# Routed experts on tiles of 128 sorted tokens in place of dense experts

### Which function is being tuned?

```python
x = x + L1_xattn(layernorm(x), ctx, ...)
xf = layernorm(x)                                       # 1024 x 256
scores = sigmoid(xf @ gate_w.T)                         # 1024 x 16
topv, topi = top_k(scores, 2)
topv = topv / topv.sum(axis=-1, keepdims=True)
dw = zeros((T, E)).at[arange(T)[:, None], topi].add(topv)
y = mlp(xf, sw1, sw2, sw3)                              # mlp: (silu(x @ w1.T) * (x @ w3.T)) @ w2.T
for e in range(16):
    y = y + mlp(xf, w1[e], w2[e], w3[e]) * dw[:, e]
x = x + y
```

### What was edited?

The routed experts are no longer computed for every token. All eight blocks are normalised and gated first. VectorE then finds each token's two experts by reductions and comparisons, TensorE counts with matrices of ones how many earlier tokens chose the same expert, and from these each token gets two rows of a table `xs` in device memory, with a region of 1024 rows for each expert. GpSimd scatters the normalised tokens there with 16 indirect DMAs. `xs` is cleared beforehand by 16 copies of 1 MB and one of 128 KB from a tensor of zeros in device memory, issued by SyncE after the first loads of attention. A table tells for each of 31 tiles (the most that 2048 choices and 16 experts can fill, 2048 / 128 + 15) its expert and its first row. The shared expert is computed in 16 units (two halves for each block) and the routed ones in 31 units: SyncE reads a row number into a register and loads the tile, TensorE reads the expert's number into a register and addresses the weights by it. Results are stored to `ye` tile by tile, and when all are stored, 16 indirect DMAs gather two rows for each token, which VectorE multiplies by the gate's weights and adds.

```diff
+        xs = nc.dram_tensor("xs", [NE * REGION + P, D], F32).ap()
+        zeros = nc.dram_tensor("zeros", [REGION, D], F32).ap()
+        ye = nc.dram_tensor("ye", [MAXT * P, D], F32).ap()
...
+            def clear(e):
+                sp.dma_start(xs[e * REGION:(e + 1) * REGION].rearrange("(q r) d -> q (r d)", q=P),
+                             zeros.rearrange("(q r) d -> q (r d)", q=P)).then_inc(sem["zero_copied"], 16)
+            sp.wait_ge(sem["zero_copied"], 16)
+            for e in range(NE):
+                clear(e)
+            sp.dma_start(xs[NE * REGION:NE * REGION + P], zeros[0:P]).then_inc(sem["zero_copied"], 16)
...
+            sp.dma_start(x_all[:, 0:NB - 1], x_v[:, 0:NB - 1]).then_inc(sem["x_all_loaded"], 16)
+            def load_rows(i):
+                if i >= 4:
+                    sp.wait_ge(sem["rT_mm"], i - 3)
+                row = sp.value_load(tile_i[0:1, 1, i:i + 1], min_val=0, max_val=NE * REGION)
+                sp.dma_start(xt[:, i % 4], xs[bass.ds(row, P)]).then_inc(rows_loaded[i % 4], 16)
+            def store_rows(i):
+                sp.wait_ge(sem["y_done2"], NB + i + 1)
+                sp.dma_start(ye[i * P:(i + 1) * P], ys[:, i % 4]).then_inc(y_stored[i % 4], 16)
+            sp.wait_ge(sem["table_done"], 1)
+            sp.wait_ge(sem["zero_copied"], 16 * (NE + 2))
+            sp.wait_ge(sem["x_scattered"], 16 * 2 * NB)
+            for i in range(3):
+                load_rows(i)
+            for i in range(MAXT):
+                if i + 3 < MAXT:
+                    load_rows(i + 3)
+                store_rows(i)
...
+            def scatter(b, i):
+                pool.indirect_dma_start(xs[:], bass.IndirectOffsetOnAxis(ap=where_i[:, i, b:b + 1].bitcast(U32), axis=0), mn[:, b], None,
+                                        bounds_check=NE * REGION + P - 1).then_inc(sem["x_scattered"], 16)
+            def gather(b, i):
+                pool.indirect_dma_start(yg[:, b, i], None, ye[:], bass.IndirectOffsetOnAxis(ap=where_i[:, 2 + i, b:b + 1].bitcast(U32), axis=0),
+                                        bounds_check=MAXT * P - 1).then_inc(gathered[b // 2], 16)
...
+            load_up(2, 1)
+            routing_tables()
+            divide(NB * UN - 1, 1)
+            power(ers[:, 0:NB - 1], evr[:, 0:NB - 1], NB - 1, sem["e_var"], 1, sem["e_rstd"])
+            pool.wait_ge(sem["r_mm"], NB * UN)
+            for j in range(2):
+                load_down(j)
+            power(ers[:, NB - 1:NB], evr[:, NB - 1:NB], 1, sem["e_var"], 2, sem["e_rstd"])
+            for k in range(KB):
+                load_up(0, k)
+            pool.wait_ge(sem["zero_copied"], 16 * (NE + 2))
+            pool.wait_ge(sem["slots_done"], 1)
+            for b in range(NB - 1):
+                for i in range(2):
+                    scatter(b, i)
             for k in range(KB):
                 load_up(1, k)
...
+            pool.wait_ge(sem["slots_done"], 2)
+            for i in range(2):
+                scatter(NB - 1, i)
+            pool.wait_ge(sem["places_done"], 1)
+            for q in range(4):
+                pool.wait_ge(y_stored[q], 16 * ((MAXT - 1 - q) // 4 + 1))
+            for b in range(NB):
+                for i in range(2):
+                    gather(b, i)
...
+            def transpose_rows(i):
+                pe.wait_ge(rows_loaded[i % 4], 16 * (i // 4 + 1))
+                after(pe, sem["rT_lo"], i - 1)
+                for k in range(KB):
+                    mm = pe.transpose(pX[i % 2][:, k * P:(k + 1) * P], xt[:, i % 4, k * P:(k + 1) * P], ident[:])
+                mm.then_inc(sem["rT_mm"], 1)
+            def up(u, e):
+                i, b = u - SHARED, u // 2
+                if i < 0:
                     pe.wait_ge(sem["mT_lo"], b + 1)
...
+                    hi, lo = mTh[:, b], mTl[:, b]
+                else:
+                    pe.wait_ge(sem["rT_lo"], i + 1)
+                    hi, lo = xTh[:, i % 2], xTl[:, i % 2]
+                after(pe, sem["h_done"], u - 1)
+                if u == 0:
+                    pe.wait_ge(sem["g_exp"], 2)
+                if u == 1:
+                    pe.wait_ge(sem["slots_done"], 2)
+                    pe.wait_ge(sem["table_done"], 1)
+                for j, (k, w) in enumerate([(k, w) for k in range(KB) for w in (hi, lo)]):
+                    mm = pe.matmul(pU[u % 2][:, 0:2 * IE].rearrange("p (a i) -> p a i", a=2), w[:, k], w13[:, k, :, e],
+                                   start=(j == 0), stop=(j == 2 * KB - 1))
+                mm.then_inc(sem["up_mm"], 1)
+            def transpose_h(u):
+                pe.wait_ge(sem["h_done"], u + 1)
+                after(pe, sem["hT_lo"], u - 1)
+                for j in range(2):
+                    mm = pe.transpose(pH[u % 2][0:HB, j * P:(j + 1) * P], hh[:, u % 2, j * HB:(j + 1) * HB], ident[:])
                 mm.then_inc(sem["hT_mm"], 1)
...
+            def down(u, e):
+                shared = u < SHARED
+                v = u // 2 if shared else NB + u - SHARED
+                first, last = (not shared or u % 2 == 0), (not shared or u % 2 == 1)
+                if first:
+                    after(pe, sem["y_done2"], v - 1)
+                pe.wait_ge(sem["hT_lo"], u + 1)
+                for j, (r, h) in enumerate([(r, h) for r in range(2) for h in (hTh, hTl)]):
+                    mm = pe.matmul(pY[v % 2][:, 0:D], h[0:HB, u % 2, r], w2e[0:HB, r, e], start=(first and j == 0), stop=(last and j == 3))
                 mm.then_inc(sem["down_mm"], 1)
...
             for s in range(UN + 3):
                 slot((NB - 1) * UN + s, s, NB - 1, False, True)
...
+            pe.wait_ge(sem["qn_done"], NB * UN)
+            pe.wait_ge(sem["kn_done"], NB * UN)
+            pe.wait_ge(sem["v_saved"], NB * UN)
+            pe.wait_ge(sem["kT_saved"], NB * UN)
+            pe.wait_ge(sem["g_loaded"], 16)
+            for b in range(NB):
+                transpose_batch(b)
+                if b >= 1:
+                    gate(b - 1)
+                if b == NB - 1:
+                    rank_first()
+            gate(NB - 1)
+            rank_last()
+            pe.wait_ge(sem["x3_done"], NB)
+            pe.wait_ge(up_loaded[2], 16 * KB)
+            pe.wait_ge(sem["mT_lo"], NB)
+            expert = [None] * 3
+            for u in range(SHARED + MAXT + 2):
+                if u == 2:
+                    pe.wait_ge(sem["down_loaded"], 32)
+                if SHARED - 1 <= u < SHARED - 1 + MAXT:
+                    transpose_rows(u - SHARED + 1)
+                if u == SHARED:
+                    for g in range(2):
+                        pe.wait_ge(up_loaded[g], 16 * KB)
+                if u < SHARED + MAXT:
+                    e = u % 3
+                    expert[e] = expert_of(u)
+                    if u >= SHARED:
+                        expert[e] = pe.value_load(tile_i[0:1, 0, u - SHARED:u - SHARED + 1], min_val=0, max_val=NE - 1)
+                    up(u, expert[e])
+                if 1 <= u < SHARED + MAXT + 1:
+                    transpose_h(u - 1)
+                if u >= 2:
+                    down(u - 2, expert[(u - 2) % 3])
...
+            def greatest_of(src, m, pick, a):
+                n = a.stop - a.start
+                then(V.tensor_reduce(tops[:, m, a], src[:, a], AX, ALU.max))
+                then(V.tensor_tensor(eq[:, a], src[:, a], over_experts(tops[:, m, a], n), ALU.is_equal))
+                then(V.tensor_tensor(cd[:, a], eq[:, a], over_batches(prefer[:], n), ALU.mult))
+                then(V.tensor_reduce(tops[:, m + 1, a], cd[:, a], AX, ALU.max))
+                then(V.tensor_tensor(pick[:, a], cd[:, a], over_experts(tops[:, m + 1, a], n), ALU.is_equal))
...
+            def tile_table():
+                n = MAXT
+                many = lambda v: v.unsqueeze(1).to_broadcast([P, n, NE])
+                then(V.tensor_tensor(before[:, 0], numbers[:, 0:n].unsqueeze(2).to_broadcast([P, n, NE]), many(ends), ALU.is_ge))
+                then(V.tensor_reduce(tile_f[:, 0, 0:n], before[:, 0], AX, ALU.add))
+                then(V.tensor_tensor(before[:, 1], before[:, 0], many(tiles), ALU.mult))
+                then(V.tensor_reduce(tile_f[:, 1, 0:n], before[:, 1], AX, ALU.add))
+                then(V.tensor_tensor(tile_f[:, 2, 0:n], numbers[:, 0:n], tile_f[:, 1, 0:n], ALU.subtract))
+                then(V.tensor_scalar(tile_f[:, 1, 0:n], tile_f[:, 0, 0:n], float(REGION), None, ALU.mult))
+                then(V.scalar_tensor_tensor(tile_f[:, 3, 0:n], tile_f[:, 2, 0:n], float(P), tile_f[:, 1, 0:n], ALU.mult, ALU.add))
+                V.tensor_scalar(tile_i[:, 1, 0:n], tile_f[:, 3, 0:n], float(NE * REGION), None, ALU.min)
+                V.tensor_scalar(tile_i[:, 0, 0:n], tile_f[:, 0, 0:n], float(NE - 1), None, ALU.min).then_inc(sem["table_done"], 1)
...
+            def hidden(u):
+                dve.wait_ge(sem["silu_done"], u + 1)
+                after(dve, sem["hT_mm"], u - 1)
```

(260 more changed lines are left out.)

364 lines of the change are left out of this document (141 added, 223 removed).

### Where does the old version spend its time?

One profiled execution on the slowest core, in us unless ns is written; L12 is line 12 of the kernel. 1 busy time (PEld: TensorE's weight loads), 2 busy tenths in 40 slices (PEclk: granted clock), 3 DMA queues, 4 the chain that ended last, 5 costly groups with the idle time before them and its releaser, 6 DMA issues.

```text
span 763.6 us, 14783 instructions
## 1 busy us (share of the span) xinstructions
PE 654.1 (86%) x4208; PEld 581.2 (76%) x4208; DVE 626.3 (82%) x1608; ACT 495.4 (65%) x1959; POOL 315.2 (41%) x339
## 2 busy tenths in 40 slices
PE   3581605479999999999999999999987999999998
PEld 2360404368888888888888888888876999999997
DVE  3799898549999999999999999999987676667764
ACT  1535327268878788787888787888873555555553
POOL 1567465435645545546456455455455000000000
PEclk9886755679999999999999999999999999999999
DMA  8152033200000000000000000000019700000000
GB/s 276 41 194 83 27 104 118 76 6 2 8 15 8 8 21 0 7 21 7 5 16 7 14 7 7 21 0 8 15 33 351 192 9 8 7 7 7 7 8 8
DMA packets 25060, 33.54 MB, mean 44 GB/s; under 512 B 1872, under 2 KB 19904, under 8 KB 24768
## 3 DMA queue, kind: packets, MB, share of 16 engines
q1 hardware_dynamic: 20048, 23.37, 9.6%
q0 software_dynamic: 4976, 9.75, 5.6%
HBM read 25.10 MB, written 3.15 MB: 37 GB/s over the span
## 4 chain that ended last, share of the span: by engine, by line
PE 49%; DVE 33%; issue 7%; POOL 6%; ACT 2%; DMA 1%; SPq 1%; DVEq 0%; ACTq 0%
PE bank L742 12%; PE bank L762 7%; DVE ym L1288 5%; POOL small L327 4%; PE bank L683 4%; PE bank L624 4%; PE bank L672 4%; PE bank L657 4%; PE bank L650 3%; PE bank L751 3%; PE bank L636 3%; DVE yb L1290 3%; DVE yb L1280 2%; PE bank L640 2%; DVE ym L1289 2%
## 5 line engine op out<-in xcount | busy, mean ns | idle before, releaser
L327 POOL TENSOR_TENSOR small<-small,nhalf 128x2 f32<-128x2 f32 (+3 forms) x159 | 129.1, 823 | 265.3 <-DVE small L1361 134.0
L436 POOL TENSOR_TENSOR prob<-prob,small 128x512 f32<-128x512 f32 x64 | 67.8, 1060 | 96.6 <-DVE small L1274 96.6
L954 ACT ACTIVATE prob<-bank,small 128x128 f32<-128x128 f32 x256 | 90.8, 368 | 13.4 <-DVE small L1270 13.0
L742 PE MATMUL bank<-w,mTh 128*128 128x352 f32 x288 | 92.7, 324 | 0.0
L742 PE MATMUL bank<-w,mTl 128*128 128x352 f32 x288 | 92.5, 323 | 0.0
L1400 DVE SCALAR_TENSOR_TENSOR hh<-sil,dw,bank 128x176 f32<-128x176 f32 x144 | 50.8, 395 | 34.6 <-ACT sil L1008 29.0
L945 ACT ACTIVATE qkT<-bank,small 128x512 f32<-128x512 f32 x64 | 49.9, 779 | 39.8 <-PE bank L650 39.6
L930 ACT ACTIVATE qn<-bank 128x128 f32<-128x128 f32 x256 | 67.2, 286 | 9.9 <-PE bank L624 9.9
L683 PE MATMUL bank<-wp_hi,zq 128*128 128x256 f32 x256 | 69.6, 305 | 4.1 <-DVE zq L1292 2.2
L650 PEld LDWEIGHTS bank<-ident,qn 128*128 128x128 f32 x384 | 41.8, 142 | 37.8 <-DVE qn L1260 30.3
L657 PE MATMUL bank<-qkT 128*128 128x128 f32 x512 | 67.6, 275 | 1.3 <-ACT qkT L947 1.3
(11 more groups left out here) (182 smaller groups left out, 1915.4 us busy)
## 6 DMA issues: line engine op xcount, KB each, us to landing
w<-w13T POOLq DMA_DIRECT2D x6, 1056.0 KB, 8.7
stage<-w_all SPq DMA_DIRECT2D x12, 512.0 KB, 3.7
stage<-wprojT SPq DMA_DIRECT2D x8, 512.0 KB, 3.5
w2s<-w2T POOLq DMA_DIRECT2D x6, 384.0 KB, 8.6
wkvx<-w_kvxT SPq DMA_DIRECT2D x1, 2048.0 KB, 8.3
x_tok<-x SPq DMA_DIRECT2D x1, 1024.0 KB, 5.6
ctx_all<-ctxT SPq DMA_DIRECT2D x1, 1024.0 KB, 7.8
out<-x_tok SPq DMA_DIRECT2D x2, 512.0 KB, 3.1
```

What stands on the lines that cost most here:

```text
L327: pool.tensor_tensor(dst, src, nhalf[:, 0:n], ALU.pow).then_inc(done, 1)
L742: mm = pe.matmul(o[(p + par) % 2][:, 0:PW], xs[:, par, k], w13[:, k, ab, p], start=(i == 0), stop=(i == 2 * KB - 1))
L954: mm = copy(prob[:, h], pS[:, h * P:(h + 1) * P], ACT.Exp, scale=SCALE, bias=nmx[:, s % 2, h:h + 1], accum_out=rsum[:, s % 2, h:h + 1])
```

### How fast was the old version?

| | |
|---|---|
| time, median of 3 runs | 765.42 us (762.13 to 765.95) |
| span of the profiled execution | 763.6 us |
| TensorE busy (matmul) | 654.1 us, 86% |
| VectorE busy | 626.3 us, 82% |
| ScalarE busy | 495.4 us, 65% |
| GpSimd busy | 315.2 us, 41% |
| first expert matmul starts (timeline) | 583.9 us |
| TensorE busy in 590 to 755 us (stretches) | 165.0 of 165 us |
| VectorE busy in 650 to 700 us | 34.9 of 50 us |
| ScalarE busy in 650 to 700 us | 27.4 of 50 us |
| mean granted TensorE clock | 0.940; 1.00 from 590 us on |

### What happened to the run time?

The edit cost 15.6% of the run time.

The changed kernel took 883.33 us (median of 4 runs, 880.83 to 889.17), the kernel before 765.68 us (762.13 to 766.02). The ratio is 1.1564, with a 95% interval of 1.1527 to 1.16: about 118 us slower.

The account below looks back on a forecast made before the run. TensorE set the pace of the removed stage; four pieces in a row replace it: 592 + 29 + 3 + 26 + 71 + 27 = 748 us, with the 9 us stall 757 us, range 733 to 787 us.

Parts of the forecast that it names:

- the price of a routed tile: In the routed stage: 2.3 us per tile, VectorE's 1.6 us plus waits and register read; 71 us for 31 tiles.
- restarting TensorE after the tables: Between the tables and the shared units: 3 us for restarting TensorE.
- The tables: After attention: norm, gate, picks and tables, some sixty VectorE instructions waiting for each other, about 29 us, TensorE nearly idle.
- Attention: Before the tables: attention was to end near 592 us, the first term of the sum.
- The shared expert: After the tables: 16 shared units at 1.6 us each, 26 us, plus 3 us for restarting TensorE.
- Gathers and last stores: At the end: 16 gathers at 1.2 us each, 19 us; with latencies, combination and store 27 us.
- The clearing copies: During attention: 17 MB queued at about 145 us, 64 us at 262 GB/s, ahead of batch 1's context tile.
- the strongest way to a slower end: Clearing copies at only some 200 GB/s: 85 us long, stall about 28 us, kernel about 776 us; slower had chance 0.39.
- the stall that did not come: In attention: batch 1's context tile waits behind the clearing copies until 209 us, about 9 us, paid once.

Follow-up runs that it names:

- the three kernels of the experiments: Changed kernel with loads six tiles ahead of stores (737.69 us), with loads four ahead (783.13 us), or with the expert's number constant (872.51 us).

### Why was the prediction wrong?

The measured outcome, 883.33 us in place of the 757 predicted, has one main cause: SyncE issues the load of routed tile i + 4 behind the store of tile i, so each load starts only when a result is there, and TensorE wants its rows at once. Nearly all of the 31 tiles then run in a closed loop of 7.35 us: TensorE waited for a load 27 times. With the loads issued six tiles ahead in place of three, and nothing else changed, a tile took 1.75 us and the kernel 737.69 us, which is 0.9651 (0.9623 to 0.9679) of the time before. With that order mended the change is a gain of about 3.5%.

**The step that failed** is the price of a routed tile. The prediction took VectorE's four instructions of about 0.4 us, held them to be more than the matmuls, added 0.7 us for waits and for the register that TensorE reads, and put 2.3 us on a tile, 71 us on all; no load of the tile's rows stands in that price. Measured from the first transposes at 638.1 us to the last copy out at 849.2 us, it was 211 us. The price of the work was, if anything, too high: with the loads six tiles ahead a tile took 1.75 us. VectorE's four instructions came to the 1.6 us that were put on them (0.425, 0.338, 0.421 and 0.410), but TensorE was the fuller engine, busy 43.09 us of 45 against VectorE's 35.10. What was missing is that busy times set the pace only if every engine's inputs come early enough. The diff showed that they could not: in SyncE's loop the load of tile i + 3 comes first, then the wait for result i, then the load of tile i + 4; and TensorE's loop reaches the result of tile i in the step just before it asks for the rows of tile i + 4. The lead of three tiles that the loop seems to have is used up by the three steps of the pipeline. Following one tile from load to store, and asking what the next load waits for, would have shown a load of about 2 us in a row with the matmuls, for each tile.

**The clock** made it worse, as a consequence. TensorE waits half of each loop, its granted clock fell to 0.51 (near the lower level, 1.2 of 2.4 GHz), and the matmuls of one loop took 3.53 us (0.69, 1.54, 0.43 and 0.87), where with the loads ahead, at a granted clock of 1.00, TensorE was busy 1.72 us for a tile. By these two numbers the clock is some 1.8 us of the 5.6 that a tile cost too much, by estimate; the other 3.8 are the load (2.07 us), the copy out, the issue of the store and the reading of the row number ahead of it. The prediction had allowed 3 us for restarting TensorE after the tables and nothing for the routed tiles.

**The tables** were sized well: 29 us in the prediction, 30.0 us in the trace (from the last row of attention at 583.0 us to the finished table at 613.0). Attention ended at 583.0 us and not at 592. Of these 9 us, 3 were in the estimate, since in the kernel before the last row came at 588.9 us. Another 5 were there when attention's first tile of the context was asked for, at 136.2 us against 141.1 before; the three kernels of the experiments, whose program is the same up to there, had 138.1, 140.1 and 140.8 us, so this time spreads by 4.6 us where the program is the same, and no effect of the change is shown in it. What makes it differ is open.

**The shared expert** with TensorE's restart was put at 29 us. From the table to the first rows on TensorE it was 25.1 us: the up matmuls of 15 of its 16 units were done by 634.6 us, and then TensorE waited 3.5 us for the first rows. They could be loaded only when all 16 scatters had landed, and the scatters, which are in none of the prediction's terms, ran beside the shared units from 607.3 us on. The last one landed at 635.0 us, 6.7 us after its issue, behind two weight loads of 1056 KB in the same queue; scatters shortly ahead of these took 2.4 to 3.2 us.

**Gathers and last stores** were put at 27 us and took 30. An indirect DMA kept GpSimd busy for about 1.0 us with 0.3 us between two, 1.3 us in place of the 1.2 that were estimated.

**The clearing copies** were expected to hold attention up by 9 us, and the strongest way to a slower end was that they hold it up by 28 us. Neither happened: they took 54.0 us where 64 were put on them, and were done 1.4 us before the queue was needed, so the slower end came from elsewhere. That what is issued behind them has to wait was right: a load of 128 KB, issued 25.5 us after the first copy, landed 28.8 us after its own issue. The Trainium skill ("DMA: Bandwidth & Descriptors", "Two DMAs through the same engine are not ordered") has descriptors of one queue of one DMA engine start in order; that wait agrees with it.

Put together from the trace, the end at 879.1 us is 583.0 for attention, 30.0 for the tables, 25.1 to the first rows, 211.1 for the routed tiles and 29.9 for the rest. Against the terms that were predicted (592, 29, 29, 71 and 27) that is -9.0, +1.0, -3.9, +140.1 and +2.9 us, and -9 us for the stall that did not come: 757 + 122.1 = 879.1. Only the routed tiles are far off. In the kernel with the loads six tiles ahead the routed tiles took 61.2 us and the execution ended at 736.4 us, 21 us below the predicted time; 9 of these are the stall and 10 the tiles.

### What carries over to other kernels?

When one engine's program both loads inputs and stores results, its order sets how far the loads can run ahead: write down for each load which wait stands in front of it, and in which step of the consumer its data is wanted. A lead counted in buffers is worth only what is left after the depth of the consumer's pipeline. When no engine is full in a profile, look for a closed loop in the chain of waits, and try the order of issue first: here it was worth 146 us (883.33 to 737.69).

### What did the runs show of the hardware?

Copies of 1 MB from device memory to device memory in runs of 8 KB moved 16.9 MB in 54.0 us, 313 GB/s, faster than the mean of the opening loads into the chip (262 GB/s in the first 12 us, their start included). The Trainium skill ("DMA: Bandwidth & Descriptors", "Latency and other measured facts") gives 207 GB/s for copies between tensors in device memory at a row pitch of 512 KiB; the copies here, whose rows follow on each other, were faster than that.

A load of a tile's 128 KB took 2.0 to 2.1 us from issue to landing in the median of each of these kernels, so in a loop that waits for it, the load costs more than all of VectorE's work on the tile (1.59 us). A load behind other work in its queue took longer: 28.8 us behind the clearing copies, and the last scatter 6.7 us behind two weight loads, against 2.4 to 3.2 us shortly ahead of them. The Trainium skill ("DMA: Bandwidth & Descriptors", "Anatomy of one DMA", for DMAs from GpSimd) has a fixed part of about 2.0 us in each DMA; the loads here, issued by SyncE, took about that long as a whole.
